# A fused state-space, attention and mixture-of-experts kernel: who stores the expert products, when the experts begin, and who scales the returned rows

## The chip, the cores and the metric

The kernel runs on 1 core of one Trainium2 chip. The metric is the device time of one execution in microseconds (us), as the median of several runs. Engines are named as the profile names them: PE (TensorE), DVE (VectorE), ACT (ScalarE), POOL (GpSimd), and SP (SyncE), which only issues DMAs here; "PEld" is the weight load of PE.

## The reference, cut to what matters

2048 tokens of width 128 pass two layers. Layer 0 is a two-way state-space scan plus a small mixture of 8 experts. Layer 1 adds to its input x an attention with 16 heads and a mixture with 64 experts, of which each token takes 8. The change touches layer 1 alone:

```python
xn = _layernorm(x)
x = x + attn(xn, Wq, ..., bias_table) + ffn(xn, gate_w, ..., Wg, Wu, Wd, Sg, Su, Sd)

# attn: 16 heads of dimension 8, batches of 1024 tokens
energy = einsum('bhqd,bhkd->bhqk', q, k) + bias_table[rel]
att = softmax(energy / (sqrt(128) * temp))
out = einsum('bhqk,bhkd->bhqd', att, v) @ Wp + bp

# ffn: rw[t, e] is nonzero for the 8 chosen experts of token t
expert_out = silu(x @ Wg[e].T) * (x @ Wu[e].T) @ Wd[e].T
out = einsum('eth,te->th', expert_out, rw) + shared(x)
```

## The kernel before

**Steps.** Layer 1 is one long software pipeline of 284 steps, and every engine's program loops over the same steps. A head has 16 steps (8 tiles of 128 queries, in two halves of keys). In steps 0 to 255 PE makes `query_scores` (4 matmuls into three rotating PSUM banks, `unit_bank`), and DVE takes the row maximum of each bank (`largest`, L1447, two a step). In steps 28 to 283 PE makes the transposed scores of a block (`key_scores`, L1017), ACT takes their exponential (`exponentials`, L731, one a step, one block ahead), and PE multiplies with V (`with_v`, L1036, for two blocks every second step). So steps up to 255 have both halves of the work, and the last 28 only the second.

Once a head, PE turns the maxima (`maxima_turned`) and DVE splits them into three bf16 parts (`maxima_parts`); SP writes them out and reads them back into the queries. Once a head too, DVE copies the accumulated product (`products_copied`, to `OT`), PE turns it (`products_turned`) and DVE divides it (`divide`). Both turns take a bank of the three that rotate, in the order of `UNIT`.

**Experts.** Before the steps POOL starts 128 indirect DMAs (L590) that scatter each token's row to 8 slots sorted by expert, in DRAM (`d_xs`). They give 192 tiles of 128 slots, worked off as 96 pairs, one a step, in the 96 steps from `PAIRS_FROM`. At that step SP waits for all 128 scatters and loads the first 10 pairs of rows (`load_rows`, L484). For a pair, PE turns the rows (L1093), makes gate and up (L1104, 8 matmuls) and down (L1115, 4 matmuls); ACT evacuates the rows (L738), makes the tanh (L745) and copies the products to `m_y`, a ring of 4 (L752); DVE makes the hidden row (L1501, L1505). DVE has also, one operation a step in the first of these steps, the routing weights (L1436 to L1439).

SP's program for the pair p is, in this order: load the rows of pair p + 10 (L484), load the two experts' weights of pair p + 5 (L471 reads the expert's number, L478 loads) once PE has done `down_pair(p)`, and store the products of pair p to `d_ys` (L489) once ACT has copied them. The weights stand in a ring of 5 pairs.

**Returned rows.** When all products are stored and the weights w8 are there (L1555, `w8_ready`), POOL gathers the rows back: for each of 16 token tiles 8 indirect DMAs of 128 rows (L601) into `ybuf`, a ring of 4 tiles; from tile 4 on it waits until the tile four before is used up (`y_used`). DVE adds them (`routed`, L1512): 8 multiply-adds of 128x128 a tile, each a row of `ybuf` times its weight w8 plus `resid`. They are spread over the steps by `routed_step`, one DVE instruction for each n = 8 t + k:

```python
    t, k = divmod(n, TOPK)
    step = PAIRS_TO + 4 + 13 * (t + 1) // 2 + 4 * k // 5
    return step if step <= BLOCKS else BLOCKS + 3 * (step - BLOCKS) // 2
```

With `PAIRS_TO` = 176 that places 109 of the 128 in the steps, the last one of tile 11 at step 266. The rest follow after the attention's output projection (L1174) has been added (L1563).

Of the kernel before, what the change touches and what calls it, by code (L numbers as in the profile page):

```python
# [17 lines left out]
TILES = TOK // P  # L18
# [54 lines left out]
PAIRS_FROM, PAIR_STEPS = 80, 96  # L73
# [22 lines left out]
def numbered_units():  # L96

    units = {}
    for step in range(STEPS + 2):
# [24 lines left out]
def build(nc, A):  # L124
    ctx = ExitStack()
    with ctx:
# [205 lines left out]
        qk_psum = sem("qk_psum"); v_psum = sem("v_psum"); v_set = sem("v_set")  # L332
# [56 lines left out]
        def _(sp):  # L389
# [116 lines left out]
            for step in range(STEPS):  # L506
                block = step - LAG
                if step % 16 == 1 and 0 < step // 16 <= HEADS:
                    maxima_rows(step // 16 - 1)
# [10 lines left out]
                for p in pairs_of(step):  # L520
# [4 lines left out]
                    store_products(p)  # L525
# [7 lines left out]
        def _(pool):  # L533
# [68 lines left out]

            for k in range(4):
# [6 lines left out]
        def _(sc):  # L610
# [142 lines left out]

            sc.wait_ge(sact_ready, 2 * CHUNKS)
# [22 lines left out]
            for g in range(TILES // TB):  # L777
                sc.wait_ge(attT_psum, g + 1)
                sc.activation(attT[:, g * 512:(g + 1) * 512], bank[g % 2], ACT.Copy).then_inc(attT_ready, 1)

        @block.tensor
        def _(pe):
# [345 lines left out]
            for step in range(STEPS):  # L1128
# [10 lines left out]
                if step % 16 == 1 and 0 < step // 16 <= HEADS:  # L1139
                    maxima_turned(step // 16 - 1)  # L1140
                if block % 16 == 1 and block > 16:
# [36 lines left out]
        def _(dve):  # L1178
# [328 lines left out]
            def routed():  # L1507

                for t in range(TILES):
                    dve.wait_ge(y_in[t % YBUFS], 16 * TOPK * (t // YBUFS + 1))  # L1510
                    for k in range(TOPK):
                        last = dve.scalar_tensor_tensor(resid[:, t, :], ybuf[t % YBUFS][k], w8[:, t, k:k + 1], resid[:, t, :], ALU.mult, ALU.add)  # L1512
                        if k < TOPK - 1:
                            link(last)
                        else:
                            last.then_inc(y_used, 1)
                        yield

# [3 lines left out]
            sums, summed = routed(), 0  # L1522
            for step in range(STEPS):
# [5 lines left out]
                if summed < TILES * TOPK and step >= routed_step(summed):  # L1529
# [98 lines left out]
```

## Time and profile before

| what | value |
|---|---|
| median of 3 runs | 1219.13 us (1214.87 to 1219.66) |
| the profiled execution's own time | 1216.46 us |
| its span, first to last instruction | 1214.7 us |
| PE busy | 952.9 us (78%) |
| DVE busy | 948.1 us (78%) |
| ACT busy | 704.9 us (58%) |
| POOL busy | 329.5 us (27%) |
| granted PE clock, mean | 0.913 of full |

The profile is of one execution; a time in it counts from the span's start. Busy shares are means over parts with quite different limits, so the rows further down are by stretch. A row of a stretch gives its from:to, its length, the busy time with the number of instructions in brackets (of PE, PEld, DVE, ACT and POOL, or of PE and PEld alone), the granted PE clock, the share that the DMA engines were busy, and GB/s. A group of rows by line gives an engine's busy time with the number of its instructions behind an x; "idle before" is how long the engine stood still ahead of them and what ended that. Counting L731, one a step, tells the step: step 80 comes at 649 us, step 176 at 1004 us, step 186 at 1020 us, step 256 at 1163 us, and the last exponential starts at 1193 us.

### The profile page before, as it was taken

Reading aid. Unit: us, or ns where it says so; the run is one execution under the profiler, and the core shown is the slowest. Engines: PE = TensorE matmul, PEld = TensorE weight load, DVE = VectorE, ACT = ScalarE, POOL = GpSimd, SP = SyncE. Lnnn points to the kernel's source line nnn. Section 1 sums busy time; section 2 is a strip of 40 time slices with the busy share of each in tenths; the row PEclk is TensorE's granted clock in tenths of the full one; section 3 lists DMA queues with packets and bytes.
Section 4 is the critical chain, followed back from the end, with each engine's and each line's share of the span. In section 5 each row is a group of like instructions: output and inputs, shape, how many; then the busy total and the mean of one; then the engine's idle time right before and its main releaser. Section 6 shows DMA issues by size and latency. Waiting matters only on the chain.

```text
span 1214.7 us, 18963 instructions
## 1 busy us (share of the span) xinstructions
PE 952.9 (78%) x5806; PEld 583.9 (48%) x5806; DVE 948.1 (78%) x1993; ACT 704.9 (58%) x1316; POOL 329.5 (27%) x313
## 2 busy tenths in 40 slices
PE   0833499999998959487774998989897997777785
PEld 0522388888887754242222655655564562222212
DVE  7399999999999668668884996757575767898963
ACT  0597688888888015114663665656564665554573
POOL 0239300000004110677774000000000006775560
PEclk9967699999999979688997998989899999988988
DMA  8700012222211012893333566666666653332221
GB/s 293 276 23 11 18 49 59 63 61 62 57 53 29 12 27 87 184 187 95 74 65 87 148 165 165 167 167 166 164 169 175 166 153 67 66 67 47 51 51 42
DMA packets 125742, 123.49 MB, mean 102 GB/s; under 512 B 17427, under 2 KB 106475, under 8 KB 125611
## 3 DMA queue, kind: packets, MB, share of 16 engines
q1 hardware_dynamic: 103797, 94.74, 27.1%
q10 hardware_dynamic: 12630, 8.65, 6.4%
q0 software_dynamic: 9216, 18.89, 5.7%
q8 instruction: 48, 0.79, 0.3%
q14 instruction: 51, 0.42, 0.1%
HBM read 79.49 MB, written 43.13 MB: 101 GB/s over the span
## 4 chain that ended last, share of the span: by engine, by line
PE 34%; DVE 30%; POOL 10%; issue 9%; ACT 7%; SPq 5%; DMA 4%; ACTq 0%; DVEq 0%; POOLq 0%
DVE arena L1275 11%; POOL d_xs L590 10%; PE psum L867 6%; PE psum L1036 5%; ACT arena L656 5%; PE psum L1104 5%; DVE arena L1278 5%; DVE nmh L1447 5%; DMA arena<-in_w 4%; PE psum L1115 3%; PE psum L1017 2%; PE psum L992 2%; DVE resid L1512 2%; SPq L471 2%; PE psum L1093 2%
## 5 line engine op out<-in xcount | busy, mean ns | idle before, releaser
L1447 DVE TENSOR_REDUCE nmh<-psum 128x1 f32<-128x512 f32 x512 | 332.5, 686 | 103.9 <-PE psum L992 88.8
L656 ACT ACTIVATE arena<-arena,ABC 128x256 f32<-128x256 f32 x608 | 254.5, 497 | 47.7 <-PE psum L867 23.8
L867 PE MATMUL psum<-arena 128*128 128x256 f32 x1024 | 230.3, 384 | 15.9 <-DVE arena L1278 9.2
L601 POOL DMA_INDIRECT arena<-d_ys,slots x128 | 122.5, 957 | 406.6 <-DVE small L1555 349.0
L867 PEld LDWEIGHTS psum<-arena 128*128 128x128 f32 x1024 | 194.7, 192 | 44.8 <-DVE arena L1278 13.6
L1275 DVE SCALAR_TENSOR_TENSOR arena<-arena,decay 128x512 f32<-128x512 f32 x302 | 212.1, 742 | 2.6 <-ACT arena L656 2.2
L992 PE MATMUL psum<-arena 51*128 51x512 bf16 x512 | 104.5, 401 | 74.1 <-DVE nmh L1447 60.1
L590 POOL DMA_INDIRECT d_xs<-xsT,slots x128 | 124.9, 975 | 78.3 <-issue 78.3
L1278 DVE TENSOR_SCALAR arena<-arena 128x512 f32<-128x512 f32 x304 | 114.7, 418 | 0.0
L731 ACT ACTIVATE silu_g<-psum,small 128x1024 f32<-128x1024 f32 x64 | 71.3, 1115 | 65.5 <-PE psum L1017 51.3
L1017 PE MATMUL psum<-arena 51*128 51x512 bf16 x512 | 104.4, 407 | 5.3 <-ACT up L731 2.9
L731 ACT ACTIVATE arena<-psum,small 128x1024 f32<-128x1024 f32 x64 | 71.4, 1115 | 51.1 <-PE psum L1017 33.6
L1017 PEld LDWEIGHTS psum<-arena 51*128 51x128 bf16 x512 | 25.8, 95 | 139.9 <-issue 80.7
L1501 DVE SCALAR_TENSOR_TENSOR zeros<-zeros,psum 88x256 f32<-88x256 f32 x96 | 39.7, 414 | 68.3 <-ACT zeros L745 68.3
L992 PEld LDWEIGHTS psum<-arena 51*128 51x128 bf16 x512 | 28.2, 95 | 127.0 <-DVE nmh L1447 102.8
L574 POOL DMA_INDIRECT xnT<-d_y,slots x16 | 17.5, 1094 | 251.1 <-DMA d_y<-xsT 246.5
L731 ACT ACTIVATE up<-psum,small 128x1024 f32<-128x1024 f32 x64 | 71.1, 1111 | 23.3 <-PE psum L1017 23.3
L731 ACT ACTIVATE p_more<-psum,small 128x1024 f32<-128x1024 f32 x64 | 71.2, 1112 | 23.2 <-PE psum L1017 23.2
L1036 PE MATMUL psum<-up,V 128*9 128x512 f32 x256 | 74.7, 666 | 0.0
L1036 PE MATMUL psum<-silu_g,V 128*9 128x512 f32 x256 | 74.7, 666 | 0.0
L1036 PE MATMUL psum<-arena,V 128*9 128x512 f32 x256 | 69.4, 621 | 1.0 <-ACT p_more L731 1.0
L1036 PE MATMUL psum<-p_more,V 128*9 128x512 f32 x256 | 69.4, 622 | 0.0
(245 smaller groups left out, 1411.4 us busy)
## 6 DMA issues: line engine op xcount, KB each, us to landing
arena<-in_w SPq DMA_DIRECT2D x192, 152.0 KB, 2.3
d_xs<-zeros SPq DMA_DIRECT2D x50, 256.0 KB, 2.1
arena<-d_xs SPq DMA_DIRECT2D x96, 128.0 KB, 2.7
d_ys<-xsT SPq DMA_DIRECT2D x96, 128.0 KB, 2.4
corner_p<-d_runs ACTq DMA_DIRECT2D x27, 192.0 KB, 6.2
w_gu<-in_w_gu SPq DMA_DIRECT2D x13, 256.0 KB, 2.7
up<-in_w_gu SPq DMA_DIRECT2D x12, 256.0 KB, 2.7
d_parts<-arena SPq DMA_DIRECT2D x6, 512.0 KB, 2.7
```

What stands on the lines that cost most here:

```text
L590: pool.indirect_dma_start(d_xs, bass.IndirectOffsetOnAxis(ap=slots[:, t, k:k + 1], axis=0), xn1[:, t, :], None).then_inc(scattered, 16)
L601: pool.indirect_dma_start(ybuf[t % YBUFS][k], None, d_ys, bass.IndirectOffsetOnAxis(ap=slots[:, t, k:k + 1], axis=0)).then_inc(y_in[t % YB ...
L656: last = sc.activation(of_state(w, c), both_ways(w, h), ACT.Copy, scale=ABC[:, 1, c:c + 1])
L731: sc.activation(Pt[block % 4], psum[:, first:first + 1024].rearrange("p (a n) -> p a n", a=2), ACT.Exp, scale=inv).then_inc(p_ready, 1)
L867: last = pe.matmul(bank[5 + v % 2][:, 2 * h * P:2 * (h + 1) * P], diagC[:, c, :], of_state(w, c), start=(c == 0), stop=(c == CH - 1))
L992: last[b] = pe.matmul(out[b], Qs[rows, n * LEN + q * P:n * LEN + q * P + P], Ks[rows, n * LEN + a * 512:n * LEN + a * 512 + 512], start=Tr ...
L1017: last = pe.matmul(bank[first + b], Ks[rows, n * LEN + kt * P:n * LEN + kt * P + P], Qs[rows, n * LEN + h * 512:n * LEN + h * 512 + 512], ...
L1036: last = pe.matmul(bank[4][r:r + HD + 1, :], V[:, b * QT + kt, n, :], Pt[block % 4][:, b, :], start=(kt == 0), stop=(kt == QT - 1))
L1104: last = pe.matmul(bank[6][0:I1, m * PW + a * P:m * PW + (a + 1) * P], m_w[:, p % WBUFS, a, m * I1:(m + 1) * I1], m_xT[p % 2][:, a * P:(a ...
L1275: dve.scalar_tensor_tensor(cur, prev, decay[:, 0:1], cur, ALU.mult, ALU.add).then_inc(step, 1)
L1278: dve.tensor_scalar(cur, cur, -H_MAX, H_MAX, ALU.max, ALU.min).then_inc(step, 1)
L1447: dve.tensor_reduce(nmh[:, n % 2, b * QT + q, a:a + 1], bank[(2, 3, 5)[u % 3]].rearrange("p (a n) -> p a n", a=1), X, ALU.max, negate=True ...
```

## The change

There are five edits.

1. The products of a pair are stored by POOL, with `dma_start` in a loop over all 96 pairs ahead of the gathers, and no longer by SP.
2. `PAIRS_FROM` goes from 80 to 88, so the pairs lie in steps 88 to 183, and `PAIRS_TO`, from which `routed_step` counts, is 184.
3. The maxima are turned (and written by SP) at step 2 of a head in place of step 1, the products are turned and divided three steps later.
4. Each returned row is first multiplied by its weight on ACT, in place (`scaled`, 128 activations of 128x128, L757 of the new kernel). ACT waits for the tile's gathers, and tells DVE with `y_scaled` once a tile.
5. DVE adds a tile's 8 scaled rows as a tree: 512, 256 and 128 columns wide (L1528), and then the 128 columns to `resid` (L1531). These are 4 pieces a tile instead of 8; the pieces of tile t stand where `routed_step` has the rows of tile t + 1.

```diff
-PAIRS_FROM, PAIR_STEPS = 80, 96
+PAIRS_FROM, PAIR_STEPS = 88, 96
...
-        if step % 16 == 1 and 0 < step // 16 <= HEADS:
+        if step % 16 == 2 and 0 < step // 16 <= HEADS:
             units["maxima", step // 16 - 1] = len(units)
-        if (step - LAG) % 16 == 1 and step - LAG > 16:
+        if (step - LAG) % 16 == 4 and step - LAG > 16:
             units["products", (step - LAG) // 16 - 1] = len(units)
...
         def _(sp):
...
-            def store_products(p):
-
-                sp.wait_ge(my_ready, p + 1)
-                sp.dma_start(d_ys[p * PW:(p + 1) * PW].rearrange("(a p) d -> p a d", a=2), m_y[:, p % 4, :, :]).then_inc(my_out[p % 4], 16)
...
                         load_weights(p + WBUFS)
-                    store_products(p)
...
         def _(pool):
...
+            for p in range(PAIRS):
+                pool.wait_ge(my_ready, p + 1)
+                pool.dma_start(d_ys[p * PW:(p + 1) * PW].rearrange("(a p) d -> p a d", a=2), m_y[:, p % 4, :, :]).then_inc(my_out[p % 4], 16)
             for k in range(4):
                 pool.wait_ge(my_out[k], 16 * (PAIRS // 4))
...
         def _(sc):
...
+            def scaled():
+
+                sc.wait_ge(w8_ready, 1)
+                for t in range(TILES):
+                    sc.wait_ge(y_in[t % YBUFS], 16 * TOPK * (t // YBUFS + 1))
+                    for k in range(TOPK):
+                        last = sc.activation(ybuf[t % YBUFS][k], ybuf[t % YBUFS][k], ACT.Copy, scale=w8[:, t, k:k + 1])
+                        if k == TOPK - 1:
+                            last.then_inc(y_scaled, 1)
+                        yield
...
                     exponentials(block + 1)
+                while made < TILES * TOPK and step >= routed_step(made):
+                    next(products)
+                    made += 1
...
                 sc.activation(attT[:, g * 512:(g + 1) * 512], bank[g % 2], ACT.Copy).then_inc(attT_ready, 1)
+            for _ in range(made, TILES * TOPK):
+                next(products)
...
             def routed():
 
                 for t in range(TILES):
-                    dve.wait_ge(y_in[t % YBUFS], 16 * TOPK * (t // YBUFS + 1))
-                    for k in range(TOPK):
-                        last = dve.scalar_tensor_tensor(resid[:, t, :], ybuf[t % YBUFS][k], w8[:, t, k:k + 1], resid[:, t, :], ALU.mult, ALU.add)
...
+                    rows = arena[:, 3 * QUARTER + TOPK * DIM * (t % YBUFS):3 * QUARTER + TOPK * DIM * (t % YBUFS + 1)]
+                    dve.wait_ge(y_scaled, t + 1)
+                    n = TOPK * DIM // 2
+                    while n >= DIM:
+                        link(dve.tensor_tensor(rows[:, 0:n], rows[:, 0:n], rows[:, n:2 * n], ALU.add))
+                        n //= 2
                         yield
+                    dve.tensor_tensor(resid[:, t, :], resid[:, t, :], rows[:, 0:DIM], ALU.add).then_inc(y_used, 1)
+                    yield
...
-                if summed < TILES * TOPK and step >= routed_step(summed):
+                if summed < TILES * PIECES and step >= routed_step(2 * summed + TOPK):
                     next(sums)
                     summed += 1
```

The first place to look at is SP's program in the middle of the pairs. Before, one pair has these rows (L484 rows, L471 and L478 weights, L489 products):

```order
602 L484 DMA arena<-d_xs 128x256 [waits mxT_psum]
603 L471 TENSOR_LOAD etab [waits my_psum]
604 L471 ISA x2
605 L478 ISA
606 L478 DMA arena<-in_w 128x304
607 L471 TENSOR_LOAD etab
608 L471 ISA x2
609 L478 ISA
610 L478 DMA arena<-in_w 128x304
611 L489 DMA d_ys<-xsT 128x2x128 [waits my_ready]
```

In the changed kernel a pair has these rows of SP:

```order
603 L484 DMA arena<-d_xs 128x256 [waits mxT_psum]
604 L471 TENSOR_LOAD etab [waits my_psum]
605 L471 ISA x2
606 L478 ISA
607 L478 DMA arena<-in_w 128x304
608 L471 TENSOR_LOAD etab
609 L471 ISA x2
610 L478 ISA
611 L478 DMA arena<-in_w 128x304
```

The store and its wait for `my_ready` are gone from SP. POOL's program now has them between the scatters and the gathers:

```order
32 L584 DMA d_xs<-xsT,slots 25600x128 [waits slots_ready,xs_zero]
33 L584 DMA d_xs<-xsT,slots 25600x128 x127
34 L599 DMA d_ys<-xsT 128x2x128 [waits my_ready] x96
35 L595 DMA arena<-d_ys,slots 128x128 [waits my_out3,my_out2,w8_ready,my_out1,my_out0]
36 L595 DMA arena<-d_ys,slots 128x128 x31
37 L595 DMA arena<-d_ys,slots 128x128 [waits y_used]
```

Row 34 is the new one; the gathers keep their waits.

The second place is the end of DVE's program, from the last products of attention. Before (L1471 copy, L1478 and L1481 divide, L1563 output projection, L1512 a returned row):

```order
1511 L1481 TENSOR_TENSOR xnT<-psum,rec 128x16x8 [waits rec_ready]
1512 L1512 SCALAR_TENSOR_TENSOR resid<-arena,w,resid 128x128
1513 L1512 SCALAR_TENSOR_TENSOR resid<-arena,w,resid 128x128 [waits ln_step] x4
1514 L1512 SCALAR_TENSOR_TENSOR resid<-arena,w,resid 128x128 [waits y_in1]
1515 L1512 SCALAR_TENSOR_TENSOR resid<-arena,w,resid 128x128 [waits ln_step] x4
1516 L1471 COPY w_gu<-psum 128x512 [waits pv_done,ln_step]
1517 L1478 RECIPROCAL rec<-psum 128x16 [waits unit_psum]
1518 L1481 TENSOR_TENSOR xnT<-psum,rec 128x16x8 [waits rec_ready]
1519 L1563 TENSOR_TENSOR resid<-resid,psum 128x512 [waits fin_psum] x4
```

After (L1528 a level of the tree, L1531 the addition to `resid`, L1579 the output projection):

```order
1407 L1531 TENSOR_TENSOR resid<-resid,arena 128x128 [waits ln_step]
1408 L1528 TENSOR_TENSOR arena<-arena 128x512 [waits y_scaled]
1409 L1528 TENSOR_TENSOR arena<-arena 128x256 [waits ln_step]
1410 L1485 COPY w_gu<-psum 128x512 [waits pv_done,ln_step]
1411 L1492 RECIPROCAL rec<-psum 128x16 [waits unit_psum]
1412 L1495 TENSOR_TENSOR xnT<-psum,rec 128x16x8 [waits rec_ready]
1413 L1579 TENSOR_TENSOR resid<-resid,psum 128x512 [waits fin_psum] x4
1414 L1528 TENSOR_TENSOR arena<-arena 128x128 [waits fin_ready]
1415 L1531 TENSOR_TENSOR resid<-resid,arena 128x128 [waits ln_step]
```

Rows 1408 and 1409 are the first two pieces of tile 11; its last two, 1414 and 1415, now stand behind the output projection, and 16 more pieces (tiles 12 to 15) follow. Before, tile 11 is finished in the steps. The third place is the end of ACT's program after the change (L728 exponential, L757 a row scaled, L791 the copy for the output projection):

```order
1007 L728 ACTIVATE arena<-psum,small 128x1024 [waits pv_done,st_psum]
1008 L757 ACTIVATE arena<-arena,w 128x128
1009 L728 ACTIVATE p_more<-psum,small 128x1024 [waits pv_done,st_psum]
1010 L757 ACTIVATE arena<-arena,w 128x128
1011 L791 ACTIVATE xsT<-psum 128x512 [waits my_out3,my_out2,attT_psum,my_out1,my_out0]
1012 L791 ACTIVATE xsT<-psum 128x512 [waits attT_psum] x3
1013 L757 ACTIVATE arena<-arena,w 128x128 x4
1014 L757 ACTIVATE arena<-arena,w 128x128 [waits y_in1]
```

Before, only exponentials and the four copies stand there. Now 76 rows are scaled in the steps up to 255, 24 between the last exponentials, and 28 behind the copies.

## Rows read from the trace of the kernel before

**Rows 1.** The page's chain of work that ended last, by line.

```profile
DVE arena L1275 11%; POOL d_xs L590 10%; PE psum L867 6%; PE psum L1036 5%; ACT arena L656 5%; PE psum L1104 5%; DVE arena L1278 5%; DVE nmh L1447 5%; DMA arena<-in_w 4%; PE psum L1115 3%; PE psum L1017 2%; PE psum L992 2%; DVE resid L1512 2%; SPq L471 2%; PE psum L1093 2%
```

**Rows 2.** Busy time by stretch: PE, PEld, DVE, ACT, POOL, clock, DMA, GB/s.

```profile
560.40:649.40 89.00, 67.80 (x505) 18.93 (x505) 73.36 (x131) 56.08 (x54) 65.50 (x68) 0.96 0.31 65
662.40:1004.00 341.60, 310.46 (x2284) 192.99 (x2282) 235.89 (x451) 205.95 (x383) 0.00 (x0) 0.95 0.64 163
1004.00:1019.70 15.70, 11.77 (x95) 3.90 (x93) 11.94 (x23) 10.57 (x11) 10.37 (x11) 1.00 0.32 65
1019.70:1162.60 142.90, 104.24 (x680) 29.11 (x680) 123.77 (x259) 74.18 (x71) 96.10 (x102) 0.89 0.32 59
1162.60:1193.40 30.80, 27.72 (x195) 6.43 (x195) 12.57 (x37) 26.94 (x28) 16.05 (x17) 0.92 0.16 41
```

**Rows 3.** The timelines of POOL and of PE around step 80.

```profile
656.33 0.96 POOL L590 DMA_INDIRECT d_xs<-xsT,slots  x1 [0.30 <-issue]
...
649.18 0.38 PE L992 MATMUL psum<-arena 51*128 51x512 bf16 x2
660.69 0.69 PE L1093 MATMUL psum<-ident,arena 128*128 128x128 f32 x2 [11.13 <-DMA arena<-d_xs]
```

**Rows 4.** Gate and up matmuls (L1104) in three stretches, 8 a pair.

```profile
662.40:999.40 337.00, 106.05 (x760) 91.98 (x760) 0.94 0.64 164
670.30:702.60 32.30, 10.56 (x80) 8.97 (x81) 1.00 0.61 164
747.20:788.00 40.80, 13.69 (x104) 12.09 (x104) 0.99 0.63 171
```

**Rows 5.** The timeline of SP's queue over one pair: start, length, instruction.

```profile
714.50 1.45 SPq L478 DMA_DIRECT2D arena<-in_w  x2
715.99 0.43 SPq L489 DMA_DIRECT2D d_ys<-xsT  x1
716.47 0.47 SPq L484 DMA_DIRECT2D arena<-d_xs  x1
717.83 1.44 SPq L478 DMA_DIRECT2D arena<-in_w  x2
```

**Rows 6.** Weights loaded, down matmuls done by 732.5; PE's wait; its sum.

```profile
L478 SPq DMA_DIRECT2D arena<-in_w x34: 342/343/367, 669.5 to 730.2; - x34
...
L1115 PE MATMUL psum<-arena x80: 273/275/421, 667.6 to 731.9; 88*128 88x128 f32 x80
...
741.16 2.01 PE L1104 MATMUL psum<-w_dn,arena 128*88 128x128 f32 x8 [4.45 <-DMA arena<-in_w]
...
PE psum L1104 <- DMA arena<-in_w: 20.8, 9, 5.0
```

**Rows 7.** Groups by line and shape: the operations nearest to the new ones.

```profile
L1512 DVE SCALAR_TENSOR_TENSOR resid<-arena,w,resid 128x128 f32<-128x128 f32 x128 | 43.8, 345 | 1.2
L1367 DVE TENSOR_TENSOR arena<-arena 128x512 f32<-128x512 f32 x1 | 0.7, 693 | 0.0
L1371 DVE TENSOR_TENSOR arena<-arena 128x256 f32<-128x256 f32 x1 | 0.4, 424 | 0.0
L1372 DVE TENSOR_TENSOR arena<-arena 128x128 f32<-128x128 f32 x1 | 0.4, 378 | 0.0
L656 ACT ACTIVATE arena<-arena,ABC 128x256 f32<-128x256 f32 x608 | 254.5, 497 | 47.7 <-PE psum L867 23.8 <-DVE arena L1278 15.3 <-DVE arena L1275 7.2
L675 ACT ACTIVATE xsT<-psum 128x128 f32<-128x128 f32 x24 | 6.1, 255 | 0.0
```

**Rows 8.** POOL's gathers: durations of one (min/median/max), and the last of them.

```profile
L601 POOL DMA_INDIRECT arena<-d_ys,slots x128: 947/952/1185, 1006.3 to 1185.5; - x128
...
1185.47 0.95 POOL L601 DMA_INDIRECT arena<-d_ys,slots  x1 [0.30 <-issue]
```

**Rows 9.** Landing of layer 0's gathers (L574), and DVE's last instructions.

```profile
DMA to landing us min/median/max: 2.5/2.6/3.4
...
1204.87 7.08 DVE L1512 SCALAR_TENSOR_TENSOR resid<-arena,w,resid 128x128 f32<-128x128 f32 x19
```

More of the change, by code:

```diff
@@ L98, in numbered_units @@
     units = {}
-    for step in range(STEPS + 2):
+    for step in range(STEPS + 6):
         if step < BLOCKS:
@@ L331, in build @@
         lg1_psum = sem("lg1_psum"); sc1_ready = sem("sc1_ready"); inv_ready = sem("inv_ready")
-        qk_psum = sem("qk_psum"); v_psum = sem("v_psum"); v_set = sem("v_set")
+        qk_psum = sem("qk_psum"); v_psum = sem("v_psum"); y_scaled = sem("y_scaled")
         part_ready = sem("part_ready"); parts_out = [sem(f"parts_out{k}") for k in range(2)]
@@ L507, in _ @@
                 block = step - LAG
-                if step % 16 == 1 and 0 < step // 16 <= HEADS:
+                if step % 16 == 2 and 0 < step // 16 <= HEADS:
                     maxima_rows(step // 16 - 1)
@@ L752, in products_out @@
                 sc.activation(m_y[:, p % 4, :, :].rearrange("p a d -> p (a d)"), bank[7][:, PW:2 * PW], ACT.Copy).then_inc(my_ready, 1)
+            def scaled():
[7 more added lines that the diff above has]
+                        yield
+            products, made = scaled(), 0
             sc.wait_ge(sact_ready, 2 * CHUNKS)
@@ L1138, in _ @@
                     query_scores(step)
-                if step % 16 == 1 and 0 < step // 16 <= HEADS:
+                if step % 16 == 2 and 0 < step // 16 <= HEADS:
                     maxima_turned(step // 16 - 1)
-                if block % 16 == 1 and block > 16:
+                if block % 16 == 4 and block > 16:
                     products_turned(block // 16 - 1)
@@ L1509, in routed @@
                 for t in range(TILES):
-                    dve.wait_ge(y_in[t % YBUFS], 16 * TOPK * (t // YBUFS + 1))
-                    for k in range(TOPK):
-                        last = dve.scalar_tensor_tensor(resid[:, t, :], ybuf[t % YBUFS][k], w8[:, t, k:k + 1], resid[:, t, :], ALU.mult, ALU.add)
[L1513 to L1516, printed above, removed]
+                    rows = arena[:, 3 * QUARTER + TOPK * DIM * (t % YBUFS):3 * QUARTER + TOPK * DIM * (t % YBUFS + 1)]
[4 more added lines that the diff above has]
+                        n //= 2
                         yield
+                    dve.tensor_tensor(resid[:, t, :], resid[:, t, :], rows[:, 0:DIM], ALU.add).then_inc(y_used, 1)
+                    yield
             work = weights()
@@ L1522, in _ @@
             sums, summed = routed(), 0
+            PIECES = 4
             for step in range(STEPS):
@@ L1533, in _ @@
                     largest(step, 1)
-                if step % 16 == 1 and 0 < step // 16 <= HEADS:
+                if step % 16 == 2 and 0 < step // 16 <= HEADS:
                     maxima_parts(step // 16 - 1)
-                if block % 16 == 1 and block > 16:
+                if block % 16 == 4 and block > 16:
                     divide(block // 16 - 1)
@@ L1555, in _ @@
                     dve.memset(small[:, 26:27], 0.0).then_inc(w8_ready, 1)
-                while summed < TILES * TOPK and step >= routed_step(summed):
+                while summed < TILES * PIECES and step >= routed_step(2 * summed + TOPK):
                     next(sums)
@@ L1564, in _ @@
             dve.wait_ge(fin_ready, TILES // TB)
-            for _ in range(summed, TILES * TOPK):
+            for _ in range(summed, TILES * PIECES):
                 next(sums)
```

## The prediction

> **What bounds the kernel now.** I began with the page's chain. Layer 0's scan (L1275, L1278) is untouched. Two entries of layer 1 are odd: POOL's scatter (L590) stands on the chain with 10%, and so do weights still being loaded (4%) and SP's register reads (L471, 2%) [rows 1]. So I cut layer 1 into stretches and counted steps by the exponentials, one a step [rows 2]:
>
> - Steps 27 to 80, scores and no pairs: 89.0 us for 53 steps, 1.68 each.
> - Step 80: PE stands still 11.1 us for the first expert rows. POOL's last scatter starts only at 656.3, while PE's last scores are of 649.2 [rows 3].
> - The 96 pairs: 337.0 us for 95 of them, 3.55 each, though in clean parts 10 pairs take 32.3 us (3.23) and 13 take 40.8 (3.14) [rows 4].
> - Steps 176 to 186, nothing beside attention: 15.7 us for 10, 1.57 each. Steps 186 to 256, with returned rows: 142.9 for 70, 2.04 each, DVE busy 87% [rows 2].
> - The last 28 steps: 30.8 us, ACT busy 26.9 of them: here ACT is the bound [rows 2].
> - The end: behind the output projection DVE does 19 multiply-adds in 7.1 us [rows 9].
>
> Why do the pairs take 3.55? SP's queue over one pair: weights at 714.50, store 0.43, rows 0.47, the next weights at 717.83 [rows 5]. That is 3.33 us with no wait shown, more than the 3.14 to 3.23 that PE needs. So SP falls behind, and the ring of weights runs dry. The count shows it: by 732.5 SP has issued 34 weight loads, 17 pairs, which with the 5 loaded early makes 22, while PE has finished down for 20 (80 matmuls) and so has freed the ring for 25 [rows 6]. SP is three pairs late. Soon PE waits 4.45 us for weights, and the next 8 matmuls take 2.01 us instead of 8 x 13.69/104 = 1.05: the clock is at half of its level after the stop [rows 4, 6]. There are 9 such waits, 20.8 us [rows 6], and what they cost with the slow clock behind them is the difference between 3.55 and 3.2 a pair.
>
> **Part 1, experts from step 88.** The 11.1 us wait at step 80 goes, and 8 steps without pairs come in its place: 8 x 1.68 = 13.4. They end at about 663, behind the last scatter (656.3 and under 5 us to PE [rows 3]), so nothing is left to wait for. **+2.3 us** here. These steps are taken from the other end.
>
> **Part 2, the store on POOL.** SP's pair shrinks by 0.43 and the 0.05 behind it, to 2.85 us, under PE's 3.14 [rows 4, 5]. SP then issues weights as the ring comes free, four pairs or some 12 us before use, and that covers even the load for which PE waited until 741.2: it is not among the 34, so it was issued after 730.2, under 11 us before [rows 6]. POOL stands idle through the pairs (0.00 busy [rows 2]); it has to take one store a pair. The trace has no plain DMA of POOL. The nearest is an indirect one of 128 rows: 0.95 us and 0.30 until the next [rows 8]. The store has 256 rows: between 1.25 and twice that, 2.5 us, both under 3.14. The first 21 pairs at 3.23, where DVE's weights are made, and 74 at 3.14 give 300 us; I leave 5 for waits that stay (a late maxima row, loads of the bias corners) and take 305 for 337: **-32**. Bounds: -16, if half of the waits are of crowded DMA engines and not of SP, and -37.
>
> The skill speaks against this: "SBUF — State Buffer" (SBUF: two separate sides) of the Trainium skill says that while DVE runs an operation in its two-port mode GpSimd can't write the descriptors of its DMAs, and gives a DMA of 620 ns that took 3100. In the trace POOL's gathers, of the same kind, take 0.947 to 1.185 us beside a DVE that is 87% busy [rows 2, 8]. By that row the pairs stay at 3.2 us. By the page's factor, an estimate, a store would take five times 0.95, 4.8 us, and be the bound.
>
> **Part 3, rows by tree.** A tile costs DVE 8 x 0.345 = 2.76 us now, with the links about 2.95 (19 in 7.08 [rows 9]). The tree is 0.69 + 0.42 + 0.38 + 0.35 = 1.84, with links 1.9 [rows 7]. That saves 1.0 us a tile, 0.16 a step. DVE is the bound in most of a step, not in all of it: I take 0.13. So 62 steps (194 to 255) take 1.91 each, 118.4, and the ten before them 15.7 as now: 134.1 against 158.6 (142.9 + 15.7) for what was 80 steps. **-24.5**. Of this, 8 x 1.57 = 12.6 are steps that now lie ahead of the pairs. What ACT adds is hidden here. An ACT copy of 128 columns took 0.255 from PSUM; the operation nearest to the new ones in source and scale took 0.497 for 256 columns [rows 7], so a scaling lies between, and I take 0.28, near the one of equal width, with 0.37, the middle, as the upper end. 76 are 21 us in 134, and ACT's 72 exponentials are 75 more. That is 72% busy. If none of it were hidden, +21; if DVE's saving counted in full, -2.
>
> ACT waits for a tile's gathers ahead of its exponentials, so a late gather would stop attention. A tile's gathers take 8 x 1.25 = 10.0 us [rows 8], a tile's steps 6.5 x 1.91 = 12.4, so POOL keeps ahead.
>
> **Part 4, the last 28 steps.** ACT is the bound, and 24 scalings go between its exponentials: 24 x 0.28 = 6.7, or 9 at the upper end. ACT has 3.9 us idle [rows 2], most of it in waits that partly remain. **+6**.
>
> **Part 5, the end.** Here something new is late. The gathers of tile 15 wait until tile 11 is used up. Before, that was at step 266, inside the steps. With 8 steps less behind `PAIRS_TO`, and each tile's sum where the next tile's rows were, tile 11's last two pieces come behind the output projection, at what is 1204.9 now. From there: two pieces 0.8; 8 gathers, the last of which starts 7 x 1.25 = 8.8 later and lands 2.6 after that [rows 8, 9]; 8 scalings 2.3; 4 pieces 1.9; together 16.4 against 7.1 now [rows 7, 9], with POOL's reaction some 17. **+10**. Tiles 12 to 14 are done meanwhile.
>
> **Part 6, turns moved.** Same instructions. PE's turn of the products no longer waits for DVE's copy, but `with_v` in the same step waits for it too. The maxima are needed eight steps later. **-1**, between -4 and +2.
>
> **Sum.** +2.3 - 32 - 24.5 + 6 + 10 - 1 = -39 us. The profiled execution took 1216.5; less 39 that is 1177.5. That execution lies 2.7 below the median of the runs, inside their range, so I give **1178.5** for a median.
>
> **Rivals.**
> - *Weights are late anyway* (16%). Half of the 9 waits are due to crowded DMA engines. For it: the DMA share is 0.64 in the pairs against 0.32 outside [rows 2]. Against it: clean parts have 0.61 and 0.63, and the count of loads shows SP late [rows 4, 6]. Part 2 gives -16: 1194.
> - *ACT takes DVE's place in the tail* (8%). Scalings stand ahead of an exponential for which PE waits. Against it: 72% busy, exponentials one block ahead. Part 3 gives -24.5 + 8 + 8 or so: 1194; all of the 21: 1200.
> - *POOL's store is slow*, the side that is slower than now (4%). The parts other than 2 sum to -7.2. It decides where 95 pairs lose that, 0.08 each: at a store of 3.55 + 0.08 = 3.63 us, for from 3.2 on POOL's period is the pair's. At 3.75, three times a gather's 1.25, the pairs take 356, +19, and the kernel 1231. Against it: no gather took above 1.2 beside a busy DVE [rows 8]. By the page's 4.8 us the pairs would take 456.
> - *More is gained* (6%): all of -37, DVE's full saving and little in part 4 give 1165 or less.
> - The forecast (66%): 1165 to 1190.
>
> Both middle rivals together give 1210. The range reaches down to 1164 and up to 1197. 0.5%, or 6 us, is about what a measurement can tell from no change here. Faster needs under 1213: all cases but the slow store and a sum of the two rivals with something more: 0.92; the same 0.04; slower 0.04.
>
> **What would show it.** In the profile after: no wait of PE for `d_xs` at step 88; SP's pair rows without a store, and the wait of L1104 for weights under 5 us in sum; 95 pairs in 300 to 310 us with a clock of 0.97 or more; POOL's stores at 1 to 2.5 us each. Steps 194 to 256 near 1.9 us. In the last 28 steps ACT above 95% busy. At the end POOL's last eight gathers behind the output projection, with DVE idle some 10 us for them. I am wrong if PE still waits for weights, if POOL's stores run without a gap, or if ACT waits for gathers in the steps.

## The result and the profile after

The changed kernel takes **1176.7 us** (median of 4 runs, 1173.7 to 1180.8) against 1217.0 for the one before in the same runs. The ratio is **0.9678**, 95% interval 0.9627 to 0.9730: 39 us (33 to 45) faster. The forecast was 1178.5 in 1164 to 1197.

First the page: busy time by engine, and the chain by engine and by line.

```profile
PE 935.9 (80%) x5806; PEld 578.3 (49%) x5806; DVE 932.5 (79%) x1929; ACT 740.5 (63%) x1444; POOL 399.9 (34%) x409
...
PE 48%; DVE 32%; ACT 7%; issue 6%; POOL 4%; ACTq 2%; DMA 1%; SPq 0%; POOLq 0%; DVEq 0%
DVE arena L1289 11%; PE psum L1050 8%; DVE nmh L1461 7%; PE psum L1118 6%; PE psum L881 6%; ACT arena L653 5%; DVE arena L1292 5%; PE psum L1006 5%; PE psum L1129 4%; POOL arena L595 4%; PE psum L1031 4%; PE psum L1107 2%; PE psum L947 2%; ACTq L373 2%; PE psum L1014 1%
```

POOL's scatter, the weights and SP's register reads have left the chain [rows 1]. POOL's gathers (L595, 4%) are new in it. The stretches that answer to [rows 2], with the columns as there: steps 27 to 80; the pairs and up to step 184; steps 184 to 194; 194 to 256; the last 28; and the end.

```profile
569.70:656.90 87.20, 66.53 (x489) 18.07 (x490) 71.38 (x126) 56.23 (x55) 61.90 (x65) 0.96 0.32 64
673.70:980.90 307.20, 297.47 (x2284) 184.45 (x2282) 235.48 (x451) 205.31 (x383) 68.35 (x96) 1.00 0.68 182
980.90:995.30 14.40, 10.85 (x80) 2.84 (x78) 11.84 (x21) 10.55 (x11) 9.26 (x11) 1.00 0.43 62
995.30:1106.60 111.30, 81.85 (x610) 23.08 (x610) 99.32 (x189) 87.08 (x139) 80.77 (x84) 0.98 0.35 64
1106.60:1139.70 33.10, 27.04 (x199) 6.81 (x198) 9.98 (x26) 32.79 (x50) 25.04 (x26) 1.00 0.21 54
1139.70:1173.80 34.10, 9.95 (x60) 8.12 (x60) 11.11 (x25) 12.17 (x35) 9.66 (x9) 0.64 0.19 50
```

The pairs are 34 us shorter and PE has its full clock in them. A step behind them takes 111.3/62 = 1.80 us, not 2.04. The last 28 steps are 2.3 longer, with ACT busy in nearly all of them. And the steps begin 9.3 us later (step 27 at 569.7 for 560.4), though of the change only the first turn of the maxima lies ahead of step 27; more on that below.

The gate and up matmuls of 95 pairs, as in [rows 4], all that PE waited for longest in the pairs, and SP's queue over one pair, as in [rows 5]:

```profile
673.70:976.20 302.50, 99.44 (x760) 86.64 (x760) 1.00 0.69 184
```

```profile
PE psum L1118 <- DVE arena L1519: 4.8, 6, 1.2
PE psum L1107 <- ACT w_dn L735: 0.8, 1, 0.8
PE psum L1006 <- DVE nmh L1461: 0.6, 2, 0.3
```

```profile
749.05 1.44 SPq L478 DMA_DIRECT2D arena<-in_w  x2
750.54 0.43 SPq L484 DMA_DIRECT2D arena<-d_xs  x1
752.23 1.43 SPq L478 DMA_DIRECT2D arena<-in_w  x2
753.70 0.43 SPq L484 DMA_DIRECT2D arena<-d_xs  x1
754.89 1.44 SPq L478 DMA_DIRECT2D arena<-in_w  x2
```

The first of these two rounds takes SP 3.18 us from load to load, with a wait for PE in it; 302.5 us for 95 pairs, PE's own pace, are 3.18 a pair too. The second takes 2.66, with a row load and no wait. Without a wait a round was 3.33 before, so the store had cost SP 0.67 us of it, more than the 0.48 that the prediction took off. SP's waits in the pairs, in us, times and longest, first the main one now, then two of before:

```profile
SPq L471 <- PE psum L1129: 20.1, 31, 2.4
```

```profile
SPq L489 <- ACT xsT L752: 11.8, 11, 2.6
SPq L471 <- PE psum L1115: 5.6, 8, 3.5
```

SP now waits for PE's down matmuls, and PE no longer for SP. Before, SP also stood 11.8 us in its stores until ACT had copied the products, with the next loads behind them in the same queue. POOL's stores, min/median/max in ns, and the time to landing of one:

```profile
L599 POOL DMA_DIRECT2D d_ys<-xsT x96: 711/712/765, 678.5 to 980.3; - x96
...
DMA to landing us min/median/max: 2.2/3.3/7.5
```

The new operations by form (busy, mean ns):

```profile
L757 ACT ACTIVATE arena<-arena,w 128x128 f32<-128x128 f32 x128 | 45.7, 398 | 11.6 <-DMA arena<-d_ys,slots 11.6
...
L1528 DVE TENSOR_TENSOR arena<-arena 128x512 f32<-128x512 f32 x16 | 11.1, 691 | 17.6 <-ACT arena L757 17.6
L1528 DVE TENSOR_TENSOR arena<-arena 128x256 f32<-128x256 f32 x16 | 6.7, 420 | 0.2
L1528 DVE TENSOR_TENSOR arena<-arena 128x128 f32<-128x128 f32 x16 | 4.6, 289 | 0.2
L1531 DVE TENSOR_TENSOR resid<-resid,arena 128x128 f32<-128x128 f32 x16 | 4.6, 286 | 0.2
```

The first row of each engine shows idle time before it: ACT stood 11.6 us for gathers and DVE 17.6 for ACT. The timeline of the end says where: DVE's last projection, the first of POOL's last eight gathers, its last one, and the last tile on ACT and DVE.

```profile
1152.71 0.69 DVE L1579 TENSOR_TENSOR resid<-resid,psum 128x512 f32<-128x512 f32 x1 [0.20 <-PE psum L1188]
...
1153.76 0.29 DVE L1531 TENSOR_TENSOR resid<-resid,arena 128x128 f32<-128x128 f32 x1
...
1154.32 1.16 POOL L595 DMA_INDIRECT arena<-d_ys,slots  x1 [13.54 <-DVE resid L1531]
...
1164.21 0.95 POOL L595 DMA_INDIRECT arena<-d_ys,slots  x1 [0.30 <-issue]
1166.80 2.44 ACT L757 ACTIVATE arena<-arena,w 128x128 f32<-128x128 f32 x8 [11.63 <-DMA arena<-d_ys,slots]
1169.28 1.48 DVE L1528 TENSOR_TENSOR arena<-arena 128x512 f32<-128x512 f32 x3 [10.09 <-ACT arena L757]
1170.79 0.29 DVE L1531 TENSOR_TENSOR resid<-resid,arena 128x128 f32<-128x128 f32 x1
```

POOL stands 13.5 us until tile 11 is used up (L1531 at 1153.76), then gathers tile 15 while DVE is idle 10.1 us. DVE ends 17.7 us behind the projection; it was 7.1 [rows 9].

### The profile page after: what moved, and what is told of

The parts are those of the page before. It is cut to its first block, busy times and chain, and to the rows that moved or that the text cites. A ratio compares the mean times of both kernels' runs of the same rounds, so it can differ in the third digit from the quotient of the medians.

```text
span 1173.8 us, 18973 instructions
## 1 busy us (share of the span) xinstructions
PE 935.9 (80%) x5806; PEld 578.3 (49%) x5806; DVE 932.5 (79%) x1929; ACT 740.5 (63%) x1444; POOL 399.9 (34%) x409
## 2 busy tenths in 40 slices
DMA packets 104238, 123.49 MB, mean 105 GB/s; under 512 B 17428, under 2 KB 81900, under 8 KB 104108
## 4 chain that ended last, share of the span: by engine, by line
PE 48%; DVE 32%; ACT 7%; issue 6%; POOL 4%; ACTq 2%; DMA 1%; SPq 0%; POOLq 0%; DVEq 0%
DVE arena L1289 11%; PE psum L1050 8%; DVE nmh L1461 7%; PE psum L1118 6%; PE psum L881 6%; ACT arena L653 5%; DVE arena L1292 5%; PE psum L1006 5%; PE psum L1129 4%; POOL arena L595 4%; PE psum L1031 4%; PE psum L1107 2%; PE psum L947 2%; ACTq L373 2%; PE psum L1014 1%
## 5 line engine op out<-in xcount | busy, mean ns | idle before, releaser
L1006 PE MATMUL psum<-arena 51*128 51x512 bf16 x512 | 102.6, 395 | 66.5 <-DVE nmh L1461 53.3
L599 POOL DMA_DIRECT2D d_ys<-xsT x96 | 68.4, 713 | 248.4 <-ACT xsT L749 244.1
L595 POOL DMA_INDIRECT arena<-d_ys,slots x128 | 124.7, 974 | 59.5 <-issue 37.5
L1031 PE MATMUL psum<-arena 51*128 51x512 bf16 x512 | 100.9, 391 | 8.6 <-ACT up L728 3.4
L728 ACT ACTIVATE silu_g<-psum,small 128x1024 f32<-128x1024 f32 x64 | 71.4, 1115 | 37.9 <-PE psum L1031 27.4
L728 ACT ACTIVATE arena<-psum,small 128x1024 f32<-128x1024 f32 x64 | 71.4, 1116 | 33.2 <-PE psum L1031 19.3
L728 ACT ACTIVATE up<-psum,small 128x1024 f32<-128x1024 f32 x64 | 71.1, 1111 | 22.9 <-PE psum L1031 22.9
L728 ACT ACTIVATE p_more<-psum,small 128x1024 f32<-128x1024 f32 x64 | 71.2, 1112 | 22.4 <-PE psum L1031 22.4
L1050 PE MATMUL psum<-silu_g,V 128*9 128x512 f32 x256 | 67.0, 602 | 7.1 <-DVE w_gu L1485 7.1
L1050 PE MATMUL psum<-arena,V 128*9 128x512 f32 x256 | 66.9, 601 | 1.5 <-ACT p_more L728 1.5
L1050 PE MATMUL psum<-up,V 128*9 128x512 f32 x256 | 66.9, 602 | 0.0
L1050 PE MATMUL psum<-p_more,V 128*9 128x512 f32 x256 | 66.8, 601 | 0.0
```

The costliest lines, as they stand in the source:

```text
L595: pool.indirect_dma_start(ybuf[t % YBUFS][k], None, d_ys, bass.IndirectOffsetOnAxis(ap=slots[:, t, k:k + 1], axis=0)).then_inc(y_in[t % YB ...
L728: sc.activation(Pt[block % 4], psum[:, first:first + 1024].rearrange("p (a n) -> p a n", a=2), ACT.Exp, scale=inv).then_inc(p_ready, 1)
L1006: last[b] = pe.matmul(out[b], Qs[rows, n * LEN + q * P:n * LEN + q * P + P], Ks[rows, n * LEN + a * 512:n * LEN + a * 512 + 512], start=Tr ...
L1031: last = pe.matmul(bank[first + b], Ks[rows, n * LEN + kt * P:n * LEN + kt * P + P], Qs[rows, n * LEN + h * 512:n * LEN + h * 512 + 512], ...
L1050: last = pe.matmul(bank[4][r:r + HD + 1, :], V[:, b * QT + kt, n, :], Pt[block % 4][:, b, :], start=(kt == 0), stop=(kt == QT - 1))
```

## The experiments

Times are medians; ratios are to the kernel before in the same runs, with 95% intervals. The stages of each profile were cut as in [rows 2].

**The store on POOL alone**

```diff
-                    store_products(p)
+            for p in range(PAIRS):
+                pool.wait_ge(my_ready, p + 1)
+                pool.dma_start(d_ys[...], m_y[:, p % 4, :, :]).then_inc(my_out[p % 4], 16)
```

> The kernel before with one edit: the products are stored from GpSimd's queue. If SP's time per pair is what makes the weights late, the waits of PE for weights (9, 20.8 us) go, the 95 pairs take 300 to 306 us instead of 337 and the kernel is 31 to 36 us faster (1181 to 1186 for 1217). If crowded DMA engines are the cause, half of the waits stay: 10 to 18 us faster. The wait of 11 us at step 80 stays in both cases.

1186.3 us, 0.9783 (0.9738 to 0.9829). Its 95 pairs:

```profile
662.90:967.40 304.50, 100.98 (x761) 88.26 (x761) 0.99 0.68 182
```

No wait of PE for weights is left, and that at step 80 stays with 11.0 us. The ratio gives 26 us (21 to 32), under the 31 to 36 expected, with an interval that reaches into them; the profiled execution was 33 us shorter than the first one of before. The crowding rival, 10 to 18, lies outside.

**The store on ACT, in place of POOL.** ACT issues the DMA behind its own copy:

```diff
                 sc.activation(m_y[...], bank[7][:, PW:2 * PW], ACT.Copy).then_inc(my_ready, 1)
+                sc.wait_ge(my_ready, p + 1)
+                sc.dma_start(d_ys[...], m_y[:, p % 4, :, :]).then_inc(my_out[p % 4], 16)
```

> The kernel before with one edit: the products are stored from ScalarE's queue, with the same hardware-made descriptors and the same number of packets as before, and no longer from SP's. If SP's issue time was what made the weights late, this gains as the store from GpSimd's queue did: 95 pairs in 302 to 308 us, no wait of PE for weights, 26 to 32 us faster. If that store gained because its DMAs have fewer and larger packets (the moved kernel has 26 thousand packets fewer on the queue of SP), PE still waits for weights here and under 10 us are gained.

1199.0 us, 0.9848 (0.9815 to 0.9880). The page's DMA queues and the pairs, and PE's longest wait in them:

```profile
q1 hardware_dynamic: 77685, 82.15, 22.9%
q10 hardware_dynamic: 38742, 21.24, 11.1%
```

```profile
665.50:985.30 319.80, 100.55 (x761) 88.61 (x760) 0.99 0.67 173
```

```profile
PE psum L1111 <- issue: 12.8, 28, 0.9
```

The packets of the stores have only moved from SP's queue (q1) to ACT's (q10): 116,427 on both together, as before. Still no wait for weights is left. So it is the store's place in SP's queue that made the weights late, and not the number of packets; larger packets from POOL are not what helped. Both kernels take two things off SP at once, the store's own time in the queue (0.67 us a pair) and its wait for ACT's copy (11.8 us in all); no run takes away one alone. But the pairs take 319.8 us, not 302 to 308. In the rounds looked at, ACT spends some 0.8 us between its copy and the next exponential (the store's issue is 0.37 of it), and in 28 places PE's down matmul stands still with no wait that the profile names. The expectation missed this cost; that it comes from ACT is argued from these rows, not shown. POOL stood idle through the pairs, and with the store there they took 304.5.

**Pairs from step 88 alone**

```diff
-PAIRS_FROM, PAIR_STEPS = 80, 96
+PAIRS_FROM, PAIR_STEPS = 88, 96
```

> The kernel before with one edit: pairs from step 88. Theory: the stop at step 80 goes for 8 steps without pairs (+2.3 us), the 80 steps behind the pairs become 72 (8 x 2.04 us less), and 28 instead of 19 returned rows are left for the end (+3.3): 9 to 12 us faster. The pairs still take 335 to 340 us with the weights late. Rival: the pairs find the rows ready but the weights' lateness grows, and less than 6 us are gained.

1198.4 us, 0.9865 (0.9813 to 0.9918), 16 us (10 to 23): more than the 9 to 12 expected, though the interval reaches into them. The pairs take 331.9 us, with 9 waits for weights of 20.8 us in sum, as many as before. Steps 194 to 256 take 117.6 us, 1.90 each and not 2.04, with the old additions on DVE:

```profile
1024.00:1141.60 117.60, 85.11 (x612) 25.47 (x612) 108.81 (x229) 65.66 (x63) 87.50 (x92) 0.96 0.34 64
```

The granted clock there is 0.96, where [rows 2] has 0.89.

**Rows scaled on ACT and added as a tree, alone**

```diff
-                        last = dve.scalar_tensor_tensor(resid[:, t, :], ybuf[t % YBUFS][k], w8[:, t, k:k + 1], resid[:, t, :], ALU.mult, ALU.add)
+                        link(dve.tensor_tensor(rows[:, 0:n], rows[:, 0:n], rows[:, n:2 * n], ALU.add))
```

> The kernel before with the returned rows scaled on ScalarE and added as a tree, nothing else. By DVE's saving alone (0.13 us a step over 70 steps, and 1.4 at the end, less 6 for ScalarE's load in the last 28 steps): 4 to 6 us faster. If the saving brings PE's clock back too (0.89 granted there before, 0.98 in the changed kernel), a step falls from 2.04 to 1.80 us: 70 steps give 17, less 2 to 6 in the last 28: 12 to 16 us faster, with a granted clock of 0.97 or more in these steps. Tile 11 is used up in the steps here (step 274), so no gather stands behind the output projection.

1210.2 us, 0.9951 (0.9918 to 0.9985): 6 us. The steps 186 to 256:

```profile
1022.20:1149.90 127.70, 93.08 (x682) 26.98 (x682) 112.75 (x216) 98.81 (x158) 90.83 (x94) 0.97 0.33 62
```

That is 1.82 us a step at a clock of 0.97, 15 less than in [rows 2]. But this execution's pairs begin 6 us later than the first one's of before, the last 28 steps are 2.0 longer and the projection comes 2.3 later. By the total the smaller expectation holds, by the stage the larger one.

**The turns alone**

```diff
-                if step % 16 == 1 and 0 < step // 16 <= HEADS:
+                if step % 16 == 2 and 0 < step // 16 <= HEADS:
                     maxima_turned(step // 16 - 1)
-                if block % 16 == 1 and block > 16:
+                if block % 16 == 4 and block > 16:
                     products_turned(block // 16 - 1)
```

> The kernel before with the maxima turned one step later and the products three steps later, nothing else. Theory: nothing on the path, within 3 us of before. Rival: the three rotating banks are less crowded at a head's start and the scores' steps outside the pairs get shorter, 0.05 us a step or more: 6 us faster or more.

1215.1 us, 0.9993 (0.9958 to 1.0028), and runs from 1206 to 1227: no difference in the total. In the profiled execution (1209.6 us), though, steps 186 to 256 are 9 us shorter, with unchanged work of DVE. So I took it once more, and the two kernels of the comparison too.

> The kernel with the turns alone moved once more, unchanged. If its short tail (steps 186 to 256 at 1.90 us, clock 0.99) is a property of the kernel, it comes again; if it was chance, a step takes up to 2.04 us at 0.89 to 0.95.

> The kernel before once more, unchanged, for a second profile. The theory is that PE's clock in the tail depends on chance as much as on the change: then the steps 186 to 256 take between 1.90 and 2.04 us with a granted clock that differs from 0.89, and step 27 begins anywhere from 560 to 571 us. If the clock is a property of the kernel, both are as in the first profile: 2.04 us and 0.89.

> The changed kernel once more, unchanged. Steps 194 to 256 again in 1.79 to 1.80 us at a clock of 0.98 if that is a property of the kernel; the pairs again in 302.5 us and 17.7 us behind the projection in either case. Step 27 at 560 to 571 us, by chance.

They took 1207.3, 1216.1 and 1181.2 us, one execution each. The stretch of steps with returned rows, for the turns alone (first and second profile), for before (second), and for the changed kernel (second):

```profile
1024.50:1157.80 133.30, 92.42 (x676) 26.60 (x676) 123.50 (x259) 74.62 (x71) 94.64 (x100) 0.99 0.34 63
```

```profile
1022.30:1155.70 133.40, 92.49 (x676) 26.64 (x677) 123.54 (x258) 74.54 (x72) 94.68 (x100) 0.99 0.34 63
```

```profile
1020.00:1162.20 142.20, 105.82 (x680) 29.46 (x680) 123.86 (x260) 74.15 (x71) 96.20 (x102) 0.86 0.31 59
```

```profile
997.20:1112.20 115.00, 87.11 (x612) 23.93 (x610) 99.32 (x189) 87.33 (x139) 80.76 (x84) 0.93 0.34 61
```

In the executions traced, the clock of this stretch goes with the kernel more than with chance: before it is 0.89 and 0.86, and 0.89 and 0.90 in the two kernels that move the store alone; with the turns alone it is 0.99 twice. DVE's busy time is the same (123.5 for 123.8) and the steps are 9 us shorter. But the two traced executions with the turns alone are among the quickest of that kernel. Over the whole execution their mean granted clock is 0.923 and 0.927, while the ten that were timed go from 0.924 (1205.7 us) down to 0.903 (1226.6 us); what this stretch got in the slow ones no trace shows. So 0.99 may be the better half of what the kernel does, and the median over ten shows no gain. For the changed kernel the clock is partly chance: 0.98 and 0.93, 1.80 and 1.85 us a step. Its pairs came again, in 302.6 us, and so did the end, 17.6 us behind the projection.

The start of the steps varies between executions of one kernel: step 27 comes at 560.4 and 570.8 in the two of before. Here the traces show with what it goes. The stretch from 440 to 490 us in these two executions (of PE, PEld, DVE, ACT and POOL):

```profile
440.00:490.00 50.00, 37.60 (x172) 21.05 (x172) 38.78 (x161) 21.47 (x32) 4.53 (x1) 0.88 0.19 71
```

```profile
440.00:490.00 50.00, 42.22 (x170) 25.07 (x172) 34.06 (x144) 21.33 (x32) 4.53 (x1) 0.80 0.13 53
```

PE needs 4.6 us more for practically the same matmuls, at a clock of 0.80 and not 0.88. The fourteen profiles of this case fall into two groups by this stretch: at 0.88 or 0.89 step 27 comes at 560.4 to 565.8 us (eight profiles), at 0.80 or 0.81 at 567.5 to 571.6 (six, both of the changed kernel among them). Why the clock falls in one execution and not in the next stays open.

The two executions of before end within 0.4 us of each other all the same: the later one stands only 4.4 us between step 80 and its first gate matmul and not 13.0, and its pairs take 332.4 us and not 337.0.

**All but the turns**

The changed kernel, with the two conditions of the turns as they were:

```diff
-                if step % 16 == 2 and 0 < step // 16 <= HEADS:
+                if step % 16 == 1 and 0 < step // 16 <= HEADS:
-                if block % 16 == 4 and block > 16:
+                if block % 16 == 1 and block > 16:
```

> The changed kernel, but maxima and products turned where they were before. If the turns cost nothing, it takes what the changed kernel takes, 1173 to 1181 us. If it is the turns that keep PE's clock up behind the pairs (0.89 granted with the old places, 0.99 in the kernel with the turns alone moved), the granted clock falls under 0.92 in steps 194 to 256, a step takes 0.1 us more, and the kernel 1183 to 1190.

1170.4 us, 0.9630 (0.9606 to 0.9655). Not slower than the change as made, rather 6 us faster, though the two intervals overlap. Of the 7.4 us that its profiled execution is shorter, 5.7 are an earlier step 27 (564.0 for 569.7) and 2.2 a shorter stretch from the last exponential to the projection; steps 194 to 256 take the same, 111.1 for 111.3:

```profile
990.10:1101.20 111.10, 82.99 (x614) 24.30 (x614) 99.46 (x189) 86.90 (x140) 79.08 (x83) 0.97 0.34 63
```

With the tree the clock is 0.97 here without the turns moved. In this execution they had nothing left to give there.

**The end, tightened**

```diff
-    step = PAIRS_TO + 4 + 13 * (t + 1) // 2 + 4 * k // 5
+    step = PAIRS_TO + 4 + 6 * (t + 1) + 4 * k // 5
```

> The changed kernel with one number changed: a tile of returned rows has 6 steps in place of 6.5. Then tile 11 is used up in step 277, and the last eight gathers run inside the steps. Theory: DVE ends 6 to 7 us behind the output projection instead of 17.7, so 10 to 12 us less than the changed kernel: 1164 to 1168. Rival: the gathers, 10 us a tile against 10.8 for 6 steps, come late for ScalarE, which then stops the exponentials: under 5 us gained, with waits of L757 for gathers in the steps.

1163.7 us, 0.9596 (0.9534 to 0.9657). POOL's last gather and DVE's last instructions:

```profile
1144.58 0.95 POOL L595 DMA_INDIRECT arena<-d_ys,slots  x1 [0.30 <-issue]
```

```profile
1153.06 0.69 DVE L1579 TENSOR_TENSOR resid<-resid,psum 128x512 f32<-128x512 f32 x1 [0.21 <-PE psum L1188]
...
1159.25 0.29 DVE L1531 TENSOR_TENSOR resid<-resid,arena 128x128 f32<-128x128 f32 x1
```

The gathers are done before the projection, and DVE ends 5.8 us behind it, not 17.7. The median fell by 13, the ratio by 0.8%; the intervals of the two ratios overlap a little, so the gain in the end rests on the profile first.

**The end, filled**

```diff
+            while made < (TILES - 1) * TOPK:
+                next(products)
+                made += 1
             for k in range(4):
                 sc.wait_ge(my_out[k], 16 * (PAIRS // 4))
...
             divide(HEADS - 1)
+            while summed < (TILES - 1) * PIECES:
+                next(sums)
+                summed += 1
+            dve.wait_ge(y_used, TILES - 1)
```

> As e8, and ScalarE scales the rows up to tile 14 ahead of its four copies for the output projection, where it stood idle 4.9 us, and DVE adds them up to tile 14 ahead of that projection's results, where it stood idle 5.2 us; only tile 15 stays behind. Theory: DVE ends 2 us behind the projection: 15 to 16 us less than the changed kernel, 1160 to 1163. Rival: the work put there delays the copies or the additions, and it is no faster than e8.

1163.7 us, 0.9553 (0.9511 to 0.9595). DVE does end 1.8 us behind the projection, but in this profile the projection comes 2.3 us later behind the last exponential (at a clock of 0.75, where the tightened end had 1.00) and steps 194 to 256 take 117.4 us (clock 0.93) for 114.3. A gain over the tightened end isn't shown.

**The end filled, and the turns back at their old places.** On top of the edit just shown:

```diff
-                if step % 16 == 2 and 0 < step // 16 <= HEADS:
+                if step % 16 == 1 and 0 < step // 16 <= HEADS:
-                if block % 16 == 4 and block > 16:
+                if block % 16 == 1 and block > 16:
```

> As e9, with the maxima and products turned at their old places: all parts of the change but the turns, and the repaired end. By the run of all but the turns (1170.4 against 1176.7) and the end of e9 (15.9 us less behind the projection), 1155 to 1161 us. If the turns do help, it takes no less than e9 (1163.7).

**1159.9 us**, 0.9541 (0.9500 to 0.9581): the fastest of all, 17 us below the change as made. From the filled end with the turns moved it can't be told. Its steps 194 to 256 are the slowest of all kernels with the tree:

```profile
989.00:1107.20 118.20, 89.13 (x614) 25.16 (x614) 100.54 (x192) 89.30 (x147) 87.57 (x91) 0.91 0.33 64
```

So the tree doesn't secure the clock: with the turns at their old places it was 0.97 twice (the tree alone, all but the turns) and 0.91 here.

## Why the prediction came out right, and which steps did not

By stage, in us, from the first profiles of both, with the second pair where it differs:

| term | forecast | first profiles | second profiles |
|---|---|---|---|
| start of layer 1's steps | 0 | +9.3 | +0.8 |
| steps 27 to 80, and on to the first pair | +2.3 | +1.9 | +7.5 |
| pairs | -32 | -34.5 | -29.8 |
| from the last pair up to step 256 | -24.5 | -32.9 | -28.5 |
| last 28 steps | +6 | +2.3 | +2.4 |
| up to the projection | 0 | +2.2 | +2.2 |
| behind the projection | +10 | +10.6 | +10.5 |
| turns | -1 | in the others | in the others |

1. **Part 2, SP is the bound of the pairs: right.** Two kernels that take the store off SP, to different engines, both lose every wait for weights; only one has fewer packets. The size held too, 302.5 for 305. Its working held less well. The store took 0.67 us off SP's round, not 0.48. And 95 rounds at 3.33 make 316 us, an estimate, not the 337 measured: the other 21 are near the 25.7 that SP waited in the pairs, 11.8 of them in its stores for ACT's copies. The prediction took the round from a stretch with no wait and left these out; what the store's own time and the waits cost each alone stays open. POOL's store took 0.71 us, below my lower bound of 1.25, and never came near 3.6. The warning of the Trainium skill, "SBUF — State Buffer" (SBUF: two separate sides), that GpSimd can't write descriptors while DVE runs in its two-port mode, did not bite: 711 to 765 ns for all 96, beside a DVE that was busy 235 of 307 us. Whether any of DVE's instructions there ran in that mode, no run shows, so this doesn't speak against the warning.
2. **Part 1, mis-sized.** I took the stop at step 80 as 11.1 us that eight steps replace. It is what is left until the scatter ends: 13.0 and 4.4 us from step 80 to the first gate matmul in two executions of the same kernel. It swallowed most of the difference in the start of the steps; the changed kernel has no such cushion, so it pays for a late start. The first gate matmul came at 662.4 and 667.3 before, and at 673.7 and 675.6 after: +8 to +11 and not +2.3.
3. **Part 3, mis-sized the other way.** DVE's saving was what I said. At equal clock, 0.99 with the turns alone and 0.98 in the changed kernel, a step went from 1.90 to 1.80 us: 0.11, forecast 0.13. What I missed is that the 2.04 I started from came with a granted clock of 0.89, the mean of stretches at 2.4 and at 1.2 GHz. In the traced executions three different edits (turns, tree, eight steps of shift) each went with 0.96 or more and a step of 1.90 or less. Hence -33 and -28 in place of -24.5. The steps were shorter where the clock was higher, at the same work of DVE; that the clock is the cause, and not a result of how the steps wait, isn't shown, and kernels with several of these edits had 0.91 to 0.98.
4. **Part 4: less than forecast.** The last 28 steps grew by 2.3 us, not 6, as ACT had 3.9 us to fill. Part of that is the clock again: it was 0.92 there before and 1.00 after. At 1.00 the 28 steps without scalings took 29.7 us in three kernels with the turns at their old places and 28.6 with the turns alone moved, so the 24 scalings cost 3.7 (33.4, all but the turns) to 4.5 us (33.1, the changed kernel). A row alone is recorded with 398 ns, but eight in a row take 2.44 us, 0.30 each; I had 0.28.
5. **Part 5, the gather behind the projection: right**, in cause and size, 17.7 us for 17. The tightened end takes it away with one number. Neither the shift alone (DVE ends 10.5 us behind the projection) nor the tree alone (5.5) has that wait. The parts alone seem to give more than the whole: the four ratios alone sum to -4.1%, the change has -3.2%. This wait would account for the difference, and so would the clock behind the pairs, which shift and tree each raise alone and which can be gained only once; but with intervals of 0.3 to 0.5% on each ratio the difference itself is hardly clear of noise.
6. **Part 6: open.** Alone the turns give nothing in total (within 0.4%), though their tail is shorter; taken out of the change it is not slower.
7. **Up to the projection: +2.2 where nothing was forecast.** That is the clock too. From the last exponential to DVE's last addition of the projection, before and after:

```profile
1193.40:1204.80 11.40, 7.70 (x64) 5.89 (x60) 3.96 (x7) 3.25 (x6) 0.00 (x0) 1.00 0.15 40
```

```profile
1139.70:1153.40 13.70, 9.95 (x60) 8.12 (x60) 3.99 (x7) 7.95 (x22) 0.95 (x1) 0.75 0.16 44
```

PE works 2.25 us longer on the same matmuls at 0.75. It isn't the added work of ACT: the kernel with the store alone on POOL has 13.8 us at 0.75 as well, and the one without the turns 11.5 at 1.00.

So 1178.5 against 1176.7 is closer than the steps deserve, and that is luck: two misses, +6 to +9 (part 1) and -4 to -8 (part 3), stood against each other, as did the two smaller ones, -4 in the last 28 steps and +2 up to the projection. Of the rivals, crowded DMA engines, ACT as the bound in the tail and the slow store are all ruled out. What stays open is why the clock differs from one execution to the next ahead of the steps, by what the turns and the shift change it behind the pairs, and how much of SP's lateness was time taken by the stores and how much waiting in order.

## What to carry to other kernels

Count a DMA queue like an engine: the time from one load to the next over a full round, without any wait, against the consumer's round; a queue 3 to 6% too slow (3.33 us for 3.14 to 3.23) showed as nine long waits of the consumer for data. Then add the waits in the queue's own order, which hold up everything behind them. Where a ring is refilled on the consumer's progress, look for the last user whose place moves behind a barrier: one late release put eight gathers, 10 us, at the end. And before a stage is priced by its step time, read the granted clock there, and take a second profile of the same kernel, for a stop in front of a stage may only be absorbing what differs from execution to execution.

## What the runs showed of the hardware that was not expected

- A plain DMA of 256 rows of 512 bytes issued from GpSimd takes it 0.71 us, less than an indirect one of 128 rows (0.95).
- The same transfer makes fewer packets there: the page counts 125,742 packets before and 104,238 after for the same 123.49 MB.
- The start of layer 1's steps varied by 10 us between two executions of one program (560.4 and 570.8), while their ends differed by 0.4 us; it went with a granted clock of 0.88 or 0.80 from 440 to 490 us.
- PE's granted clock in steps 186 to 256 was 0.86 and 0.89 with the turns at their old places and 0.99 twice with them moved, for nearly the same matmuls (680 and 676 records) and the same busy time of DVE; the stretch was 9 us of 142 shorter. What makes the clock differ isn't shown.
- Within one kernel the time went with the mean granted clock: with the turns alone, ten executions ran from 1205.7 us at 0.924 to 1226.6 at 0.903.
